# An RWKV attention stage re-ordered: early values, maxima from PSUM, reciprocals as exp of minus ln

## The edit

Values are projected as soon as a batch's `h` is there, and receptances right behind the keys, both into `PB`. The keys stay in `PA`, where the scan of the maxima and the differences read them; the copy to SBUF goes. The root that the twice normalised input needs is made first, and the plain root, with the shift, later and on GpSimd. The reciprocal of the denominator becomes a logarithm and an exponential on ScalarE. The orders of steps change on all engines, those of the channel mix among them.

```diff
 # TensorE
-            for q in QS:
-                turn(1, q)
-            pe.wait_ge(loaded_a, 16)
-            for q in QS:
-                pe.wait_ge(mixed, nth(1, q))
-                mm(PA[q], att[:, 0, :], tile(q, 2), start=True, stop=True).then_inc(kvr_out, 1)
+            turn(1, 0)
+            turn(1, 1)
+            value(0)
+            turn(1, 2)
+            value(1)
+            key(0)
+            turn(1, 3)
+            value(2)
+            key(1)
+            key(2)
+            value(3)
+            key(3)
+            for q in QS:
+                pe.wait_ge(v_copied, nth(1, q))
+                add(PB[q], [(att[:, 2, :], H[q][:, 1:T + 1]), (other[1], H[q][:, 0:T])], r_out)
             pe.wait_ge(minus_set, 1)
             for q in QS:
-                pe.wait_ge(max_run, nth(1, q))
+                pe.wait_ge(out_diff, nth(1, q))
                 add(PA[q], [(minus, PP[q][:, 1:T + 1])], added_diff, start=False)
-            pe.wait_ge(split_set, 1)
-            for q in QS:
-                add(PB[q], [(att[:, 1, :], H[q][:, 1:T + 1]), (other[0], H[q][:, 0:T])], kvr_out)
-            for q in QS:
-                pe.wait_ge(wkv_exp, nth(2, q))
-                add(PA[q], [(att[:, 2, :], H[q][:, 1:T + 1]), (other[1], H[q][:, 0:T])], kvr_out)
...
-                    (numerator, 0), (numerator, 1), (numerator, 2), (att_output, 0), (numerator, 3),
-                    (att_output, 1), (turn2, 0), (att_output, 2), (turn2, 1), (first_keys, 0), (more_keys, 0),
...
+                    (numerator, 0), (numerator, 1), (numerator, 2), (numerator, 3), (att_output, 0), (att_output, 1),
+                    (att_output, 2), (att_output, 3), (turn2, 0), (turn2, 1), (first_keys, 0), (turn2, 2),
...
 # ScalarE
-            for q in QS:
-                act.wait_ge(kvr_out, nth(1, q))
-                activation(tile(q, 5), PA[q], ACT.Copy).then_inc(kv_copied, 1)
...
+            def denominator_log(q):
+                act.wait_ge(den_made, nth(1, q))
+                activation(tile(q, 0), tile(q, 0), ACT.Ln).then_inc(den_log, 1)
+
+            def reciprocal(q):
+
+                act.wait_ge(den_log, nth(1, q))
+                activation(tile(q, 0), tile(q, 0), ACT.Exp, scale=-1.0).then_inc(den_inv, 1)
...
+                    (first_norm, 1), (weights, 0), (denominator_log, 0), (first_norm, 2), (denominator_log, 1),
+                    (first_norm, 3), (denominator_log, 2), (denominator_log, 3), (reciprocal, 0), (reciprocal, 1),
+                    (reciprocal, 2), (reciprocal, 3), (take_attention, 0), (take_attention, 1), (take_attention, 2),
...
 # VectorE
-                if twice:
+                if k == 4:
                     ve.tensor_scalar(factor[q][:], rstd[q][:, 0, :], 1.0, None, ALU.add)
...
-                ve.tensor_tensor_scan(PP[q][:, 1:T + 1], negw[:, 0:1].to_broadcast([P, T]), tile(q, 5),
+                dve.wait_ge(k_out, nth(1, q))
+                ve.tensor_tensor_scan(PP[q][:, 1:T + 1], negw[:, 0:1].to_broadcast([P, T]), PA[q],
                                       -1e38, ALU.add, ALU.max).then_inc(max_run, 1)
...
-                dve.wait_ge(den_made, nth(1, q))
-                ve.reciprocal(tile(q, 0), tile(q, 0)).then_inc(den_inv, 1)
...
-                    (invert, 0), (finish_wkv, 0), (invert, 1), (finish_wkv, 1), (second_stats, 0), (invert, 2),
-                    (normalise2, 0), (second_stats, 1), (finish_wkv, 2), (normalise2, 1), (channel_mixes, 0),
-                    (invert, 3), (channel_mixes, 1), (finish_wkv, 3), (second_squares, 0), (second_stats, 2),
...
+                    (scale_numerator, 0), (scale_numerator, 1), (scale_numerator, 2), (scale_numerator, 3),
+                    (finish_wkv, 0), (finish_wkv, 1), (finish_wkv, 2), (finish_wkv, 3), (second_stats, 0),
+                    (second_stats, 1), (normalise2, 0), (second_stats, 2), (normalise2, 1), (second_stats, 3),
...
 # GpSimd
-            root(1, True)
+            def first_root(q):
...
+                gp.tensor_tensor(rstd[q][:, 1, :], rstd[q][:, 1, :], power[:, 1, :], ALU.pow).then_inc(rstd_made[1], 1)
+
+            def plain_root(q):
+
+                gp.tensor_scalar(shift[q][:], moments[q][:, :, 0], -1.0, None, ALU.mult)
+                gp.tensor_scalar(rstd[q][:, 0, :], moments[q][:, :, 1], 1.0, EPS, ALU.mult, ALU.add).then_inc(var_plain, 1)
...
+                gp.tensor_tensor(shift[q][:], shift[q][:], rstd[q][:, 0, :], ALU.mult).then_inc(shift_set, 1)
```

More of the change, by code:

```diff
@@ L171, in build @@
             for n in ("stats_made", "moments_made", "var_eps", "rstd_made", "normed", "turned", "x_ready"))
-        shift_set, plain_made, x_plain, ones_set = (sem(n) for n in ("shift_set", "plain_made", "x_plain", "ones_set"))
+        var_plain, root_plain, shift_set, plain_made, x_plain, ones_set = (
+            sem(n) for n in ("var_plain", "root_plain", "shift_set", "plain_made", "x_plain", "ones_set"))
         h_made, h_diff, mixed, key_mixed, rec_mixed = (
             sem(n) for n in ("h_made", "h_diff", "mixed", "key_mixed", "rec_mixed"))
[L175 to L178, removed]
+        k_out, v_out, v_copied, r_out, r_tanh, max_run, kept_diff, added_diff, out_diff, out_bound, wkv_exp = (
+            sem(n) for n in ("k_out", "v_out", "v_copied", "r_out", "r_tanh", "max_run", "kept_diff", "added_diff",
+                             "out_diff", "out_bound", "wkv_exp"))
+        v_weighed, b_summed, a_summed, num_own, num_kept, den_kept, den_made, den_log, den_inv, num_made, num_scaled = (
             sem(n) for n in ("v_weighed", "b_summed", "a_summed", "num_own", "num_kept", "den_kept", "den_made",
-                             "den_inv", "num_made", "num_scaled"))
+                             "den_log", "den_inv", "num_made", "num_scaled"))
         wkv_made, att_out = sem("wkv_made"), sem("att_out")
@@ L287, in back, with key, value, numerator @@
                 return last
-            pe.wait_ge(loaded_m, 16)
-            for q in QS:
-                turn(1, q)
-            pe.wait_ge(loaded_a, 16)
-            for q in QS:
-                pe.wait_ge(mixed, nth(1, q))
-                mm(PA[q], att[:, 0, :], tile(q, 2), start=True, stop=True).then_inc(kvr_out, 1)
+            def key(q):
+                pe.wait_ge(mixed, nth(1, q))
+                mm(PA[q], att[:, 0, :], tile(q, 2), start=True, stop=True).then_inc(k_out, 1)
+            def value(q):
+                pe.wait_ge(split_set, 1)
+                pe.wait_ge(h_made, nth(1, q))
+                add(PB[q], [(att[:, 1, :], H[q][:, 1:T + 1]), (other[0], H[q][:, 0:T])], v_out)
+            pe.wait_ge(loaded_m, 16)
+            turn(1, 0)
[10 more added lines that the diff above has]
+            key(3)
+            for q in QS:
+                pe.wait_ge(v_copied, nth(1, q))
+                add(PB[q], [(att[:, 2, :], H[q][:, 1:T + 1]), (other[1], H[q][:, 0:T])], r_out)
             pe.wait_ge(minus_set, 1)
             for q in QS:
-                pe.wait_ge(max_run, nth(1, q))
+                pe.wait_ge(out_diff, nth(1, q))
                 add(PA[q], [(minus, PP[q][:, 1:T + 1])], added_diff, start=False)
-            pe.wait_ge(split_set, 1)
-            for q in QS:
-                add(PB[q], [(att[:, 1, :], H[q][:, 1:T + 1]), (other[0], H[q][:, 0:T])], kvr_out)
-            for q in QS:
+            def numerator(q):
                 pe.wait_ge(wkv_exp, nth(2, q))
-                add(PA[q], [(att[:, 2, :], H[q][:, 1:T + 1]), (other[1], H[q][:, 0:T])], kvr_out)
-            def numerator(q):
-                pe.wait_ge(r_tanh, nth(1, q))
                 pe.wait_ge(num_own, nth(1, q))
@@ L317, in att_output @@
                 pe.wait_ge(wkv_made, nth(1, q))
-                pe.wait_ge(kv_copied, nth(2, q))
+                pe.wait_ge(r_tanh, nth(1, q))
                 pe.wait_ge(plain_made, nth(1, q))
@@ L416, in _ @@
             for step, unit in (
-                    (numerator, 0), (numerator, 1), (numerator, 2), (att_output, 0), (numerator, 3),
-                    (att_output, 1), (turn2, 0), (att_output, 2), (turn2, 1), (first_keys, 0), (more_keys, 0),
[L419 to L423, removed]
+                    (numerator, 0), (numerator, 1), (numerator, 2), (numerator, 3), (att_output, 0), (att_output, 1),
+                    (att_output, 2), (att_output, 3), (turn2, 0), (turn2, 1), (first_keys, 0), (turn2, 2),
+                    (more_keys, 0), (first_keys, 1), (turn2, 3), (channel_receptance, 0), (more_keys, 1),
+                    (channel_values, 0), (first_keys, 2), (channel_receptance, 1), (channel_values, 1),
+                    (more_keys, 2), (first_keys, 3), (channel_receptance, 2), (more_keys, 3), (channel_values, 2),
+                    (turn3, 0), (channel_receptance, 3), (channel_values, 3), (turn3, 1), (columns, (0, 0)),
+                    (columns, (1, 0)), (turn3, 2), (columns, (0, 1)), (columns, (1, 1)),
```

(109 more changed lines are left out.)

9 lines of the change are left out of this document (removed).

## The program it belongs to

```python
h = _ln(x, ln1_w, ln1_b)              # x is already normalised once: twice in all
hx = _shift(h)
xk = h * tmk + hx * (1.0 - tmk)       # xv, xr alike
k = jnp.einsum('btc,dc->btd', xk, att_kw)
v = jnp.einsum('btc,dc->btd', xv, att_vw)
sr = jax.nn.sigmoid(jnp.einsum('btc,dc->btd', xr, att_rw))
rwkv = sr * _wkv(time_decay, time_first, k, v)
x = x + jnp.einsum('btd,cd->btc', rwkv, att_ow)
# _wkv, one step of the scan over positions:
ww = u + kk; p = jnp.maximum(pp, ww)
e1 = jnp.exp(pp - p); e2 = jnp.exp(ww - p)
out = (e1 * aa + e2 * vv) / (e1 * bb + e2)
ww2 = pp + w; p2 = jnp.maximum(ww2, kk)
e1b = jnp.exp(ww2 - p2); e2b = jnp.exp(kk - p2)
aa, bb, pp = e1b * aa + e2b * vv, e1b * bb + e2b, p2
```

## The kernel as it stood

| | us |
|---|---|
| median of 3 runs | 457.07 |
| lowest and highest run | 456.85, 457.08 |
| profiled execution, its own time | 459.82 |
| profiled execution, span of the trace | 458.0 |
| VectorE busy (of the span) | 385.9 (84%) |
| TensorE busy, matmuls | 337.9 (74%) |
| GpSimd busy | 287.3 (63%) |
| ScalarE busy | 208.6 (46%) |
| chain that ended last: VectorE, TensorE, GpSimd, ScalarE | 34%, 27%, 16%, 8% |

### Its profile

The page is one execution under the profiler, slowest core; times in us unless marked ns, Lnnn a source line. Parts: engine busy times, 40 slices in busy tenths (PEclk is TensorE's granted clock), DMA queues, the critical chain, the costliest instruction groups (busy, mean ns, idle before and its releaser), DMA issues.

```text
span 458.0 us, 3801 instructions
## 1 busy us (share of the span) xinstructions
PE 337.9 (74%) x1136; PEld 171.4 (37%) x1136; DVE 385.9 (84%) x527; ACT 208.6 (46%) x331; POOL 287.3 (63%) x198
## 2 busy tenths in 40 slices
PE   0597466999999889504866777677856686779996
PEld 0333144677675533101322233223422233224646
DVE  6799999998655594799999999989999899993342
ACT  2278511435324579945543444353535344442430
POOL 4659744451130120553999998999989999895100
PEclk9999797999999888755999998989999999899999
DMA  8200000000000000401234333223332344220002
GB/s 282 82 0 1 0 0 2 1 1 1 0 0 2 0 6 6 119 32 42 90 106 102 111 111 104 92 75 109 108 100 92 93 115 114 69 69 1 0 23 71
DMA packets 17559, 26.70 MB, mean 58 GB/s; under 512 B 1785, under 2 KB 6402, under 8 KB 17410
## 3 DMA queue, kind: packets, MB, share of 16 engines
q1 hardware_dynamic: 16194, 25.31, 18.4%
q10 hardware_dynamic: 1344, 1.14, 0.8%
HBM read 25.14 MB, written 1.31 MB: 58 GB/s over the span
## 4 chain that ended last, share of the span: by engine, by line
DVE 34%; PE 27%; POOL 16%; issue 14%; ACT 8%; DMA 1%; DVEq 0%; POOLq 0%; ACTq 0%
DVE SCR L983 10%; PE PS L285 6%; POOL SCR L1132 6%; DVE SCR L971 6%; PE PS L365 4%; PE PS L368 4%; PE PS L456 3%; POOL SCR L1147 3%; DVE XC L893 3%; POOL XI L1132 3%; DVE SCR L828 2%; POOL rstd L1048 2%; ACT PS L681 2%; DVE stats L749 2%; DVE SCR L764 2%
## 5 line engine op out<-in xcount | busy, mean ns | idle before, releaser
L983 DVE TENSOR_TENSOR_SCAN SCR<-PS,SCR 128x1024 f32<-128x1024 f32 x64 | 144.9, 2284 | 2.5 <-POOL SCR L1147 2.5
L681 ACT ACTIVATE PS<-DT,nega 128x511 f32<-128x511 f32 x128 | 83.0, 681 | 101.8 <-DVE SCR L983 101.8
L1132 POOL TENSOR_TENSOR SCR<-SCR,PP 128x1024 f32<-128x1024 f32 x44 | 103.1, 2350 | 13.4 <-DVE SCR L983 13.4
L456 PE MATMUL PS<-SCR,eye 128*128 128x512 f32 x176 | 87.3, 623 | 12.4 <-POOL SCR L1132 12.2
L443 PE MATMUL PS<-H,sel 128*128 128x512 bf16 x48 | 19.8, 412 | 56.3 <-DVE SCR L971 44.4
L971 DVE TENSOR_TENSOR SCR<-DU,PS 128x1024 f32<-128x1024 f32 x48 | 57.6, 1201 | 0.8 <-PE PS L443 0.7
L1042 POOL TENSOR_SCALAR rstd<-moments 128x4 f32<-128x4 f32 x20 | 5.9, 295 | 73.4 <-DVE moments L753 72.8
L456 PEld LDWEIGHTS PS<-SCR,eye 128*128 128x128 f32 x176 | 33.4, 197 | 47.8 <-issue 26.3
L1132 POOL TENSOR_TENSOR XI<-SCR,PP 128x1024 f32<-128x1024 f32 x20 | 47.2, 2367 | 2.2 <-DVE SCR L983 2.2
L1147 POOL TENSOR_TENSOR SCR<-DU,XI 128x512 f32<-128x512 f32 x32 | 41.5, 1299 | 2.5 <-DVE DU L936 2.5
L456 PE MATMUL PS<-XI,eye 128*128 128x512 f32 x80 | 39.7, 620 | 3.4 <-POOL XI L1132 3.1
(11 more groups left out here) (148 smaller groups left out, 623.7 us busy)
## 6 DMA issues: line engine op xcount, KB each, us to landing
PP<-bc_rows SPq DMA_DIRECT2D x64, 256.0 KB, 3.1
XI<-bc_rows SPq DMA_DIRECT2D x16, 256.0 KB, 3.1
sel<-in_sel_dram SPq DMA_DIRECT2D x1, 1024.0 KB
out_dram<-X SPq DMA_DIRECT2D x4, 256.0 KB, 2.3
ffn_int<-in_ffn_dram ACTq DMA_DIRECT2D x1, 576.0 KB, 6.9
X<-in_x_dram SPq DMA_DIRECT2D x2, 256.0 KB, 4.0
X<-in_x_dram ACTq DMA_DIRECT2D x2, 256.0 KB, 4.7
att<-in_att_dram SPq DMA_DIRECT2D x1, 256.0 KB, 7.0
```

Source lines behind the costliest of these rows:

```text
L456: last = mm(bank_y[:, h, :], ident, term_ring[n % TERMS][:, h, :], start=False, stop=(n % NS == NS - 1), skip_group_check=True)
L681: last = activation(decay_ring[n % 2][:, h, 1:T], DT[g][:, h, 1:T], ACT.Exp, scale=nega[:, NS * h + s:NS * h + s + 1])
L983: ve.tensor_tensor_scan(flat(state_ring[r]), flat(decay_ring[r % 2]), flat(drive_ring[r]), 0.0, ALU.mult, ALU.add).then_inc(scanned, 1)
L1132: gp.tensor_tensor(term_ring[n % TERMS], state_ring[r], c_ring[r].unsqueeze(1).to_broadcast([P, DH, T]), ALU.mult).then_inc(weighed, 1)
```

## Measured

The kernel now needs 2.0% more time.

The changed kernel took 466.39 us (median of 4 runs, 466.08 to 467.81) against 457.07 us before: 9.3 us slower, a ratio of 1.0198 with a 95% interval of 1.0169 to 1.0227. Its profiled execution, the slowest of the four, took 467.81 us, with a span of 465.4 us; that of before, of 459.82 us, had 458.0. All of these 7.4 us lie ahead of the scan of the Mamba block, which is what starts at about 205 us: its first drive product starts at 214.10 us, before at 206.72. The Mamba block itself begins earlier. At its first input matmuls the changed kernel was 10.7 us behind (151.84 against 141.12 us); 3.3 us came back up to the scan, where from 150 to 175 us the granted clock was 1.00 in the changed kernel and 0.86 in the kernel before.

What follows compares the result with a forecast made beforehand. VectorE was taken to bound the attention, VectorE and then TensorE what follows. Channel keys some 2 us sooner and statistics about 2 us more made about 4 us at the end: 453.3 us, range 448.5 to 458.0.

Steps and rivals of the forecast that it cites:

- The start of GpSimd's serial chain: Attention stage: weighed values and numerator parts, about 23 us plus waits, start at about 35 us and end near 60.
- The first output matmuls: End of the attention: they start later, near 62 us instead of 60.29, on a slowed clock.
- The last output matmuls: End of the attention: the last batch's output matmuls run near 70 us instead of 74.27.
- The first channel keys: Start of the channel mix: just after 78 us before the change, they come some 2 us sooner.
- The step that failed: Behind the first channel keys: VectorE, then TensorE are full and later work is the same, so about 4 us reach the end.
- the last batch's statistics: VectorE at the first channel keys: two batches' statistics are already behind it, worth about 2 us more.
- The way to the other side: Ahead of the channel mix: serial GpSimd work leaves TensorE cold and idle, batch overlap lost; 460 us, slower given 0.14.

## Afterwards

### Why the prediction was wrong

The forecast was 453.3 us, faster with a chance of 0.75; the change made the kernel 9.3 us slower (457.07 to 466.39).

**The main cause** is a collision of VectorE with GpSimd in the channel mix, which the order of steps of the kernel before kept small. There, three of GpSimd's four additions of the attention output to the stream ran beside one of VectorE's reciprocals, without cost to either. In the new order GpSimd's additions, fills and differences fall on VectorE's mixes, normalisations and squares. Two mixes, a normalisation and a square on the chain of waits took 9.7 us (80.44 to 90.15); with three additions and the fills moved further back, and nothing left out, they took 3.6 (80.49 to 84.06). The square alone took 4.31 us instead of 1.23. TensorE stood idle for 3.51 us behind these steps, and its next 32 matmuls took 6.75 us instead of 3.73 at a lower clock. With the additions cut to 4 of 512 columns and the fills moved back, the changed kernel took 458.38 us, 8.0 us less; the same edit on the kernel before brought 1.5 us (455.90). So some 6.5 of the 9.3 us are due to where those steps fall.

Moving the steps without leaving work out gave back only 2.9 us (463.48). In its trace the additions stretch other mixes, and 3.3 us are lost in the Mamba block, where the granted clock from 150 to 175 us was 0.86 instead of 1.00; why it was lower is open. Nor is it shown that the missing reciprocals laid the collision bare. With the reciprocals back on VectorE, in the new order, the kernel took 476.07 us and its mixes and normalisations were still stretched. The new order has it with the reciprocals and without them.

**The rest**, about 2.5 us, lies between the first channel keys and the Mamba block, but for 0.6 us outside the traced spans. In the changed kernel TensorE waits there 1.69 us for ScalarE ahead of the last receptance of the channel mix, and 0.91 us for VectorE in the feed-forward, with the additions cut or whole; the kernel before does not have these waits. They come with the new order of the channel mix: with the old order put back, TensorE was busy for 41.85 of the 42 us from 100 to 142 us, against 39.05 in the changed kernel. What they cost by themselves was not measured.

**The start of GpSimd's serial chain: nearly right.** It was put at about 35 us and its end near 60; it started at 36.02 and ended at 62.19. The first output matmuls, put near 62 us and on a slowed clock, started at 66.17, and the granted clock was 1.00 from 62 to 78 us. ScalarE had to be through with the last batch's logarithm, at 63.4, before it could load the table again (1.28 us) and make the first batch's reciprocal.

**The last output matmuls: a misread row.** The forecast took the 74.27 us of the kernel before for the last batch. It was the third; the fourth started at 85.70. In the changed kernel the last batch, put near 70 us, started at 71.60 and was done at 73.5. This gain was larger than forecast, and still did not reach the end.

**The first channel keys: no gain.** They were to come some 2 us sooner; they came at 77.97 us against 78.28. GpSimd made the third batch's root (74.91 to 76.03 us) ahead of the first batch's difference, which the first keys need, though ScalarE had that batch's normalised stream ready at 74.86.

**The step that failed** is the last one: that VectorE and then TensorE are full behind the first channel keys, that what follows is the same work, and that about 4 us should therefore reach the end. One premise of it held: the last batch's statistics, at 88.93 us in the kernel before, were made at 75.33, ahead of the first keys. But what followed took longer. From 75 to 100 us TensorE was busy for 18.86 us instead of 23.89, and VectorE for 20.23 instead of 24.33. From the first channel keys to the Mamba block's first input matmuls the kernel before took 62.8 us (78.28 to 141.12), the changed one 73.9 (77.97 to 151.84). Durations of steps were taken as fixed numbers, though GpSimd and VectorE had been shifted against each other; what they cost each other side by side was put at nothing. The late start of the output matmuls is not what cost: with the additions cut they started at 66.55 us, against 60.29 in the kernel before, and the first channel keys still came at 77.82.

**The way to the other side** that the prediction named was 460 us: TensorE idle and at a lower clock ahead of the channel mix, whose overlap between batches is lost. It had the right engine. But the larger idle time came inside the channel mix, and VectorE's stretched steps caused it; a lost overlap between the batches fits the rest of some 2.5 us. It may also have left TensorE without other work in the 3.51 us, which no run separated. Putting back the old order of the channel mix alone brought 4.5 us (461.91): that order keeps the squares clear of GpSimd, but its first channel keys come at 80.28 us, 2.3 us later.

The Trainium skill, SBUF — State Buffer, section "SBUF: two separate sides", states that VectorE and GpSimd share a pair of SBUF ports under an exclusive lock: a VectorE step in a mode that uses two ports, or one with two SBUF inputs against a GpSimd step that reads SBUF, and a GpSimd step exclude each other for a whole instruction. The trace agrees in the main: the square has two SBUF inputs and took 4.31 us, and the reciprocal has one and kept its 3.35 us beside an addition of 1.26. It does not show which step held the ports when: the square began beside fills, which read nothing, and ahead of the addition, and still ended after all of them.

### What to carry to other kernels

Before steps are reordered or a long one is taken off an engine, look at what runs beside them on the other engines: here three of four additions of GpSimd had run beside reciprocals without a collision, and in the new order part of the busy time saved on VectorE came back as longer steps. When a change shifts GpSimd against VectorE, price the shifted steps by their lengths side by side and alone, not by their mean, and look for the one stretched step that TensorE waits for. A late start of a stage may cost nothing where the steps behind it wait for something else: here the first output matmuls started 5.9 us later, and the first channel keys no later.

### What the runs showed of the hardware that was not expected

- A step of VectorE can last through several steps of GpSimd in a row. The square of 4.31 us, 1.23 without them, lasted through fills of 1.58 us, an addition of 1.26, a difference of 1.03 and a fill of 0.52, and ended 0.6 us after the last. It goes the other way too: with the additions cut, a difference of GpSimd took 2.70 us instead of 1.03 where two squares ran beside it.
- Steps with one SBUF input are stretched too, though not all: in the changed kernel the four minima against zero took 4.7 us in place of the 1.4 of the kernel before, where GpSimd's differences of the maxima ran beside them (27.63 to 32.2 us). Reciprocals were not: all four took 3.35 us.
- A logarithm and then an exponential cost a table load each, 1.28 us at 44.53 us and again at 63.42. The Trainium skill, ScalarE: Activation LUTs, section "Table sets: the hidden batching unit", has one set with both, and counts one load for a logarithm and an exponential behind it. The trace differs: it shows a load ahead of each.
